# One opening block in place of nine short stages, and glue between layers by groups of units

### Which function is being tuned?

```python
mod = silu(c) @ wmod                    # per layer: shift, scale, gate, twice
x = x + gate * module(layernorm(x) * (1 + scale) + shift)    # four times
# the first module, the prefix scan
P1, P2 = polar_orth(Wp1), polar_orth(Wp2)        # u @ vt of the SVD
q, v = x @ Wq.T, x @ Wv.T
combine = lambda left, right: rms(left @ P1.T + right @ P2.T)
h = associative_scan(combine, [identity, q...])  # over the 256 tokens
y = (h[1:] * v) @ Wc.T
```

### What does the change do?

The nine stages ahead of the transformer become one block. The gram, polynomial and product steps of the polar factors stay in their order, but the transposed factor is made by a transpose of X on PE and a copy on ACT, the polynomial takes one DVE instruction in place of three, and between the steps the engines do the norm, the turning and the projections of one unit per step, from the fourth step on. The scan keeps four pieces in flight in PSUM in place of two. The gate is multiplied into the output weight on POOL. Output, residual, norm and modulation then go group by group (8 groups of 4 tiles) over PE, DVE, ACT and POOL. The modulation vectors are written to device memory once, and rows are read from there with a transfer that repeats them on all partitions. The two glue stretches become one block each, in 4 groups of 4 units; the last gate has a block of its own for its transfer. Semaphores are cleared four times in place of three.

```diff
-def setup_stage(k):
...
-def polar_stage(k):
...
-def rows_stage(k, which, pairs):
...
-def modulate_stage(k, which, xhat, scale_row, shift_row):
...
-def residual_stage(k, which, y, gate_row):
...
-def norm_stage(k, which, xhat):
...
-def scan_stage(k, xhat, gate_row):
...
+def between_stage(k, m, y, out):
...
+            for g in range(G):
+                for dst, which, part in ((gate_row, m, 2), (scale_row, m + 1, 1), (shift_row, m + 1, 0)):
+                    sp.dma_start(dst[:, 4 * g:4 * g + 4, :],
+                                 k.vectors[4 * g:4 * g + 4, which, part, :].unsqueeze(0).to_broadcast([P, 4, P]))\
+                        .then_inc(rows_in[g], 16)
...
+                for s in range(S):
+                    last = nc.scalar.activation(out[:, g * S + s, :], k.x[:, g * S + s, :], ACT.Identity,
+                                                scale=rstd[:, g, s:s + 1], bias=minus[:, g, s:s + 1])
+                    if s % 4 == 3:
+                        last.then_inc(normal, 1)
...
+            def residual(g):
+                dve.wait_ge(rows_in[g], 48)
+                nc.vector.tensor_tensor(units(y, g), units(y, g), row(gate_row, g), ALU.mult).then_inc(gated, 1)
+                dve.wait_ge(gated, g + 1)
+                nc.vector.tensor_tensor(units(k.x, g), units(k.x, g), units(y, g), ALU.add).then_inc(added, 1)
+                dve.wait_ge(added, g + 1)
+                for s in range(S):
+                    last = nc.vector.bn_stats(stats[:, g, s, :], k.x[:, g * S + s, :])
+                last.then_inc(counted, 1)
+            def average(g):
+                dve.wait_ge(counted, g + 1)
+                for s in range(S):
+                    last = nc.vector.bn_aggr(moments[:, g, s, :], stats[:, g, s, :])
+                last.then_inc(averaged, 1)
+            def shift(g):
+                dve.wait_ge(inverted, g + 1)
+                nc.vector.scalar_tensor_tensor(out=minus[:, g, :], in0=moments[:, g, :, 0], scalar=-1.0,
+                                               in1=rstd[:, g, :], op0=ALU.mult, op1=ALU.mult).then_inc(shifted, 1)
+            for g in range(G):
+                residual(g)
+                if g:
+                    shift(g - 1)
+                average(g)
+            shift(G - 1)
...
+            for h in range(2 * G):
+                g = h // 2
+                half = slice(h * S // 2, (h + 1) * S // 2)
+                tiles = out[:, half, :].rearrange("p (b t) c -> p b t c", t=TT)
+                wide = lambda a: a[:, 2 * h:2 * h + 2, :].unsqueeze(2).to_broadcast([P, 2, TT, P])
+                pool.wait_ge(rows_in[g], 48)
+                pool.wait_ge(normal, h + 1)
+                nc.gpsimd.tensor_tensor(tiles, tiles, wide(scale_row), ALU.mult).then_inc(scaled, 1)
+                pool.wait_ge(scaled, h + 1)
+                nc.gpsimd.tensor_tensor(tiles, tiles, wide(shift_row), ALU.add)
...
+def gate_stage(k, m, gate_row):
...
+            sp.dma_start(gate_row[:, :, :], k.vectors[:, m, 2, :].unsqueeze(0).to_broadcast([P, B, P])).then_inc(rows_in, 16)
...
+def opening_stage(k, z):
...
+            sp.wait_ge(vectored, 5)
+            sp.dma_start(kept, vectors[:, :, :, :]).then_inc(stored, 16)
+            sp.wait_ge(stored, 16)
+            for dst, m, part in ((gate_row, 0, 2), (scale_row, 1, 1), (shift_row, 1, 0)):
+                sp.dma_start(dst[:, :, :], kept[:, m, part, :].unsqueeze(0).to_broadcast([P, B, P])).then_inc(rows_in, 16)
...
+            pool.wait_ge(rows_in, 48)
+            pool.wait_ge(w_in, 64)
+            for i in range(0, B, 4):
+                nc.gpsimd.tensor_tensor(Wcg[:, i:i + 4, :], gate_row[:, i:i + 4, :],
...
+            for n in range(NSTEP):
+                u = n - FIRST
+                pe.wait_ge(X_ready, n + 1)
+                for i in range(2):
+                    last = nc.tensor.matmul(two(G)[:, i, :], X[:, i, :], X[:, i, :], start=True, stop=True)
+                last.then_inc(gram, 1)
+                if n:
+                    pe.wait_ge(PT_ready, n)
+                for i in range(2):
+                    last = nc.tensor.transpose(TP[:, i * P:(i + 1) * P], X[:, i, :], k.ident[:, :])
+                last.then_inc(turned_P, 1)
+                if n == 1:
+                    modulation()
+                if 0 <= u < B:
+                    turn(u)
+                pe.wait_ge(M_ready, n + 1)
+                pe.wait_ge(PT_ready, n + 1)
+                for i in range(2):
+                    last = nc.tensor.matmul(two(XN)[:, i, :], PT[:, i, :], M[:, i, :], start=True, stop=True)
+                last.then_inc(next_X, 1)
+                if n in (1, 2):
+                    vectors_of(n - 1)
+                if 0 <= u - 1 < B:
+                    project(u - 1)
...
+                if i >= 4:
+                    pe.wait_ge(combined, i - 3)
+                    pe.wait_ge(copied, sum(len(c) for at, c in copies.items() if at < needs[i]))
+                nc.tensor.matmul(scan_z[:, i % 4, 0:m * B], PT[:, 0, :], E[:, l:l + lst * (m - 1) + 1:lst, :],
                                  start=True, stop=False)
+                nc.tensor.matmul(scan_z[:, i % 4, 0:m * B], PT[:, 1, :], E[:, r:r + rst * (m - 1) + 1:rst, :],
                                  start=False, stop=True).then_inc(z_ready, 1)
...
+            for n, (a, b) in enumerate(steps):
+                u = n - FIRST
+                turn_factor(n)
+                if 0 <= u < B:
+                    modulate(u)
+                if 0 <= u + 2 < B:
+                    inverse_deviation(u + 2)
+                act.wait_ge(next_X, n + 1)
+                act.wait_ge(turned_P, n + 1)
+                nc.scalar.activation(X[:, :, :], two(XN), ACT.Copy, scale=a).then_inc(X_ready, 1)
...
+                if 0 <= u - 1 < B:
+                    store_v(u - 1)
...
+                while finished < needs[i]:
                     inverse_rms(finished)
                     finished += 1
+                act.wait_ge(z_ready, i + 1)
+                if i >= 4:
+                    act.wait_ge(mean_ready, i - 3)
+                nc.scalar.activation(sq[:, i % 4, 0:m * B], scan_z[:, i % 4, 0:m * B], ACT.Square).then_inc(sq_ready, 1)
+                while finished < i:
+                    inverse_rms(finished)
+                    finished += 1
+            inverse_rms(NP - 1)
...
+                for j in range(4):
+                    tile = (b + j) * TT + t
+                    last = nc.scalar.activation(z[:, tile, :], k.x[:, tile, :], ACT.Identity,
+                                                scale=rstd[:, n % 2, j:j + 1], bias=minus[:, n % 2, j:j + 1])
+                last.then_inc(normal, 1)
...
+            for n, (a, b) in enumerate(steps):
+                u = n - FIRST
+                dve.wait_ge(gram, n + 1)
+                if n:
+                    dve.wait_ge(next_X, n)
+                nc.vector.scalar_tensor_tensor(out=M[:, :, :], in0=two(G), scalar=-b / a, in1=ident2, op0=ALU.mult,
+                                               op1=ALU.add).then_inc(M_ready, 1)
+                if n == 1:
+                    first_vectors()
+                if 0 <= u - 2 < B:
+                    store_q(u - 2)
+                if 0 <= u + 1 < B:
+                    normalise(u + 1)
+                if 0 <= u + 3 < B:
+                    statistics(u + 3)
+                if 4 <= n < 9:
+                    vector_part(n - 4)
...
+            def weigh(n):
...
+                H = P // 2
+                for odd, at in ((0, offs[1] + H * t), (1, P * t + 2)):
+                    level = E[:, at:at + (H - 1) * (1 + odd) + 1:1 + odd, b:b + 4].rearrange("p t b -> p b t")
+                    last = nc.vector.tensor_tensor(qv[:, n % 2, :, odd::2], level,
+                                                   vT[:, b:b + 4, P * t + odd:P * (t + 1):2], ALU.mult)
+                last.then_inc(qv_ready, 1)
...
+            def finish(n):
+                t, b = GROUPS[n]
+                tiles = k.x[:, b * TT + t:(b + 3) * TT + t + 1:TT, :]
+                dve.wait_ge(y_ready, n + 1)
+                nc.vector.tensor_tensor(tiles, tiles, y_ps[:, n % 2, :].rearrange("p (j c) -> p j c", j=4), ALU.add)\
+                    .then_inc(added, 1)
...
+        k.vectors = nc.dram_tensor("vectors", [B, 4, 3, P], F32, kind="Internal").ap()
         with ExitStack() as first:
+            z = k.sb(first, "z", [P, NT, P])
+            opening_stage(k, z)
+            clear_released_semaphores(nc)
             transformer_stage(k, z)
+            clear_released_semaphores(nc)
+            y = k.sb(first, "y", [P, NT, P])
+            between_stage(k, 1, z, y)
             mqa_stage(k, y)
             clear_released_semaphores(nc)
             mamba_stage(k, y)
+            clear_released_semaphores(nc)
+            gate_row = k.sb(first, "gate_row3", [P, B, P])
+            gate_stage(k, 3, gate_row)
+            between_stage(k, 2, y, z)
```

(179 more changed lines are left out.)

417 lines of the change are left out of this document (180 added, 237 removed).

### What does the profiler show before the change?

One profiled execution on the slowest core, in us unless ns is written; L12 is line 12 of the kernel. 1 busy time (PEld: TensorE's weight loads), 2 busy tenths in 40 slices (PEclk: granted clock), 3 DMA queues, 4 the chain that ended last, 5 costly groups with the idle time before them and its releaser, 6 DMA issues. The chain is left out here.

```text
span 5286.0 us, 167700 instructions
## 1 busy us (share of the span) xinstructions
PE 4682.0 (89%) x73526; PEld 3063.8 (58%) x73526; DVE 3314.0 (63%) x4467; ACT 2765.3 (52%) x3926; POOL 2532.8 (48%) x1380
## 2 busy tenths in 40 slices
PE   5556999999999999999999999999749998999466
PEld 4233666666666666666666666666535544555244
DVE  2245767677666676667677676767443335888654
ACT  0213666566665665566666665656413335666255
POOL 0004666666666666666666666666311114666200
PEclk9667999999999999999999999999959898999788
DMA  0001000100010001100100001000000001111000
GB/s 25 2 0 53 17 18 18 35 23 19 19 29 26 19 19 29 28 19 19 27 24 23 19 19 36 22 17 19 15 9 6 5 1 69 68 65 65 12 8 20
DMA packets 169043, 127.65 MB, mean 24 GB/s; under 512 B 122092, under 2 KB 154101, under 8 KB 166261
## 3 DMA queue, kind: packets, MB, share of 16 engines
q1 hardware_dynamic: 168309, 116.86, 7.3%
HBM read 58.01 MB, written 4.19 MB: 12 GB/s over the span
## 5 line engine op out<-in xcount | busy, mean ns | idle before, releaser
L916 POOL TENSOR_TENSOR tf_qk<-tf_qk,tf_rot 128x1024 f32<-128x1024 f32 x384 | 908.7, 2366 | 1220.8 <-DVE tf_rot L1299 1220.8
L982 PE MATMUL tf_psum<-tf_Wqkv,tf_xsT 128*128 128x512 f32 x1536 | 754.9, 615 | 69.4 <-issue 44.2
L923 POOL TENSOR_TENSOR tf_qk<-tf_qk,tf_rn 128x1024 f32<-128x1024 f32 x384 | 723.9, 1911 | 50.8 <-ACT tf_rn L1182 50.8
L1175 ACT ACTIVATE tf_sq<-tf_psum 128x1024 f32<-128x1024 f32 x384 | 393.2, 1024 | 545.6 <-DVE tf_rot L1299 545.6
L1295 DVE TENSOR_TENSOR tf_qk<-tf_psum,tf_table 128x1024 f32<-128x1024 f32 x384 | 467.6, 1218 | 278.5 <-PE tf_psum L982 277.9
L1055 PE MATMUL tf_psum<-tf_probT,tf_V 32*64 32x64 f32 (+1 forms) x27648 | 490.3, 219 | 5.7 <-issue 5.2
L982 PEld LDWEIGHTS tf_psum<-tf_Wqkv,tf_xsT 128*128 128x128 f32 x1536 | 275.0, 194 | 354.1 <-issue 343.5
L1305 DVE TENSOR_REDUCE tf_ss<-tf_sq 128x16 f32<-128x1024 f32 x384 | 457.7, 1192 | 21.4 <-ACT tf_sq L1175 21.4
L1299 DVE TENSOR_TENSOR tf_rot<-tf_psum,tf_table 128x1024 f32<-128x1024 f32 x384 | 466.2, 1214 | 0.0
L1055 PEld LDWEIGHTS tf_psum<-tf_probT,tf_V 32*64 32x64 f32 x27648 | 440.4, 133 | 43.6 <-issue 39.1
L964 PE MATMUL tf_psum<-ident,tf_qk 128*128 128x128 f32 x3072 | 409.1, 276 | 3.4 <-ACT tf_qT L1194 2.4
(11 more groups left out here) (290 smaller groups left out, 8149.1 us busy)
## 6 DMA issues: line engine op xcount, KB each, us to landing
mb_Csb<-mb_kept SPq DMA_DIRECT2D x16, 2048.0 KB, 7.1
tf_zr<-z SPq DMA_DIRECT2D x96, 128.0 KB, 2.7
z<-tf_z SPq DMA_DIRECT2D x48, 256.0 KB, 2.6
tf_Wqkv<-in_Wqkv_split SPq DMA_DIRECT2D x18, 512.0 KB, 3.7
tf_zu<-z SPq DMA_DIRECT2D x97, 64.0 KB
tf_zu<-z SPq DMA_DIRECT2D x97, 63.5 KB
tf_zsh<-tf_z SPq DMA_DIRECT2D x96, 64.0 KB
tf_zsh<-tf_z SPq DMA_DIRECT2D x96, 63.5 KB
```

Source lines behind the costliest of these rows:

```text
L916: nc.gpsimd.tensor_tensor(v, v, rot[:, kind, :], ALU.add).then_inc(added.sem, 1)
L923: nc.gpsimd.tensor_tensor(v, v, rn[:, t, HEADS * kind:HEADS * (kind + 1)].unsqueeze(2) .to_broadcast([P, HEADS, HD]), ALU.mult).then_inc(n ...
L982: last = nc.tensor.matmul(proj[:, half, :], xsT[:, step.unit(0), WIN + t * P:WIN + (t + 1) * P], Wqkv[:, c:c + 512], start=True, stop=True)
L1175: nc.scalar.activation(sq[:, kind, :], flat2(proj), ACT.Square).then_inc(squared.sem, 1)
```

### How long did it take before?

| | us |
|---|---|
| timed runs, median (range) | 5288.37 (5287.07 to 5302.88) |
| the profiled execution, its own time / its span | 5287.76 / 5286.0 |
| loads and modulation vectors | 0 to 24.6 |
| polar factors, 20 steps | 24.6 to 128.0 |
| gate rows and first norm | 128.0 to 162.6 |
| projections of 16 units | 162.6 to 216.7 |
| scan tree | 216.7 to 331.0 |
| weights by v, output, residual | 331.0 to 353.4 |
| rows, norm, modulation before the transformer | 353.4 to 401.9 |
| transformer's block | 401.9 to 3827.8 |
| glue between transformer and attention | 3827.8 to 3900.2 |
| glue between Mamba and experts | 4926.2 to 4999.3 |

### Did it help?

Run time went down by 4.8%.

The kernel after the change takes 5038.38 us (median of 4 runs, 5033.68 to 5045.11), beside 5291.59 us for the kernel before on the same chip (4 runs, 5287.07 to 5302.88). The ratio is 0.9518, with a 95% interval of 0.9495 to 0.9542: 253 us less, where 225 were forecast. The profiled execution took 5033.68 us.

What follows compares the result with a forecast made beforehand. Ahead of the transformer the kernel was taken as bound by chains, its stages running one after the other with PE half idle. Savings of 174 - 3 + 30 + 24 = 225 us gave 5063 us, range 5025 to 5108.

Steps and rivals of the forecast that it cites:

- The scan: Opening's scan, 114.3 us before: small pieces stay a chain, large ones become bound by PE, put at 95 us.
- Output, residual, norm and modulation: Last part of the opening, 70.9 us before: goes through four engines in groups of some 3.5 us of DVE, 35 us.
- the laden step: Polar step in the opening that also carries one unit's work: put at 4.5 us, against 3.6 for a bare step.
- polar factors and projections: First part of the opening: projections, done at 216.7 us before, were to end with the polar factors near 97 us.
- the opening at the lower clock: Slow end of the forecast range: the stages ahead of the transformer get the lower clock, 5108 us in total.
- The fast end of the range: Fastest total forecast, 5025 us: the scan fully bound by PE at the upper clock.
- The glue: Stretches behind transformer and Mamba, 72.4 and 73.1 us before: 42 us each, the last gate's transfer 7 more; saves 30 and 24.
- Loads and first norming: Start of the new opening block, ahead of the polar steps: put at about 7 us.
- the additional clearing of semaphores: One more clearing of semaphores, forecast to take 3 us back from the opening's saving.
- The way to a slower kernel: Transformer's 3426 us get a lower granted clock after a dense opening: 7% would cost 240 us, giving 5303; chance of slower 0.02.

### Why was the prediction right, and where it was short?

**The main cause is the opening, and in it the polar factors with the projections.** The kernel became 253 us faster; in the profiled executions 203.1 of 254.5 us are gained ahead of the transformer's first rotary product (434.10 to 231.02 us), and 148.0 of those ahead of the scan, whose start moved from 216.7 to 68.7 us. Two runs that undid parts of the new block split these 148.0 us. The same opening code was done with its projections at 67.2, 68.0 and 68.7 us in three profiled executions, so a part is good to some 1.5 us:

- 111.7 come from one block in place of eight (the title counts nine; the code opens eight there), with the shorter polar step but with the units behind the steps: in the run with that order the projections ended at 105.0 us. Its first step began at 6.1 in place of 30.8 us (24.7); its 20 steps took 73.0 in place of 97.1 (24.1); and what follows the steps took 25.9 in place of 88.8 (62.9). Of the last term 34.6 are the stage of gate rows and first norm, which is gone as a stage, and some 28 are the projections: a unit took 1.58 us there, with a granted clock of 0.96, and 3.16 in the kernel before, with 0.50. How much of these 28 us is PE's level and how much the overlap of units was not separated, and merging the blocks was not tried without the shorter step.
- 16.2 are PE's level, nearly all of it in the steps. With the units behind the steps, a step took 2.65 us at first and then 3.88, with a granted clock of 0.50; with three matmuls whose output nothing reads added to each of these bare steps it stayed at 2.65, and the projections ended at 88.8.
- 20.1 are the units' own time, hidden in the steps' gaps. Laden with a unit's norm, turning (a transpose on PE) and projections, a step took 2.78 us, 0.13 more than the bare one at the upper level.

**The term of the forecast that was mis-sized is the laden step, 4.5 us (a bare one was put at 3.6).** The polar factors and projections were therefore to end near 97 us, and ended at 68.7: a laden step took 2.78 us. The forecast gives no working for the 4.5. It seems to take PE's upper level for granted, since it keeps "the opening at the lower clock" for the far end of its range; yet its step lies near the 4.86 us of the kernel before, and that step ran at the lower level. Its gram (the product of X with itself that opens a step) took 1.22 us. With four useless matmuls put into each polar step of the kernel before, its gram fell to 0.71 us, its step from 4.86 to 3.43 us and the polar stage from 103.4 to 75.7; with the same matmuls behind the last step the steps stayed at 4.86. In the old stage PE was busy 66.54 of 103.40 us, with a wait of about 0.5 and one of about 1.05 us in each step, and stayed low. In the new one it is busy 43.25 of 50.80 us from 17.9 us on, its gram takes 0.61 us, and the units' work lies inside the waits of the chain. The Trainium skill's page "TensorE: Matmul & The Clock Gate", Part 1, says that the throttled state is the default one and that activity releases it; the gram's fall from 1.22 to 0.71 us, in the kernel after and in the old kernel with its gaps filled, agrees.

That the time fell inside the range is in part luck. The fast end of the range was the scan bound by PE throughout at the upper clock; the 28 us came from the polar steps, which the range did not name as a way to a shorter time.

**The scan was right in mechanism and a little dear in size**: forecast 95 us, with four pieces in flight in place of two and the large ones bound by PE; measured 87.7, from 114.3. With two pieces in flight it took 113.4, in a kernel that entered the scan just as the changed one does. So the whole gain hangs on the depth: two pieces leave DVE waiting 6.01 us for each large piece, four leave it 1.89. With four, the large pieces came 2.57 us apart and PE was busy 12.28 of the first 13.20 us, so they were bound by PE, as forecast. Part of the gain is PE's level again: two passes over 512 columns took up to 1.92 us with two in flight and 1.02 with four.

**Output, residual, norm and modulation were forecast at 35 us and took 41.0.** The term that was missing is DVE's pair of weighing products (scan by v), which takes 1.05 us alone and 2.96 beside POOL's products of the modulation. With POOL held back until DVE was done every pair took about 1.05 us, but POOL's 20.5 us then came behind, and the stage took 46.8 us. The overlap costs DVE time and is still the better choice for this stage.

**The glue came out as forecast**: 43.4 and 50.7 us, for 42 and 49. Loads and first norming (7 us forecast, first step at 6.3) are small, and so is the additional clearing of semaphores (3 forecast; the stretch it lies in grew by 1.4).

**The way to a slower kernel did not open.** It was that the transformer, begun behind a denser opening, would get a lower clock. From its first rotary product to the end of its last DVE row it took 3393.8 us after and 3393.7 before, at a granted clock of 0.99 both times. Attention with Mamba (5.4 us longer, clock 0.93 both times) and the experts (5.5 shorter, clock 0.89 in place of 0.86) moved with the same code; those shifts cancel here, and nothing shows that the change made them.

The errors add up: 28 us too little ahead of the scan, 7 in the scan and 2 in the clearing, against 6 too much for the output and 3 for the glue, give 28 of the 29.5 us by which the saving exceeded the forecast (254.5 in the profiled executions, 225 forecast); the rest is rounding.

### What carries over to other kernels?

Price a chain of small matmuls from their durations at both of PE's levels, and look for independent work to put between its steps before shortening the chain itself: here a whole unit's norm, turning and projections cost 0.13 us a step. Merge short stages that each end in a barrier: here that, together with the shorter polar step, took 112 us off even with the units moved behind the steps, part of it perhaps through a higher level of PE in the projections. For a tree of pieces that cross several engines, count the pieces in flight first; going from two to four took 26 us off this one, part of it through PE's level.

### What did the hardware show that was not expected?

- In these openings the granted clock reads 1.00 up to its first recorded fall, whatever PE's level. The kernel before's polar stage reads 1.00 with grams of 1.22 us, the kernel after's reads 1.00 with grams of 0.61; behind the first fall the column follows the level, as the 0.50 in the kernel before's projections shows. The Trainium skill's page "TensorE: Matmul & The Clock Gate", Part 1, warns that the clock gate's trace events on trn2 have been seen to be unreliable, and these rows agree.
- DVE products with both inputs in SBUF nearly tripled beside POOL's products (1.05 to 2.96 us a pair), while POOL's own took 1.26 and 1.37 us beside them and 1.26 alone, so that DVE paid nearly all. An add of DVE with one input in PSUM took 0.67 us where POOL overlapped it and 0.68 alone. The Trainium skill's "GPSIMD Engine Reference", section 1, says that POOL shares SBUF interfaces with VectorE and contends with DVE instructions that have two SBUF inputs; the measured pair agrees. An instruction of DVE with one SBUF tile and two values per partition as inputs, the pair that norms a unit, also went from 0.57 to 2.60 us while POOL multiplied the gate into the output weight, at 58 us of the kernel after.
- Unchanged code wandered: the transformer took between 3370.1 and 3395.0 us, from its first rotary product to the end of its last DVE row, in the eight kernels' profiled runs. The two shortest (3370.1 and 3376.9) were the old kernel with 80 matmuls added in or behind its polar steps. No run here shows why.
